# Combination, recurrence and second router as one program in periods by batch, GpSimd's products ahead of its dispatches

**Profiler page.** How to read it: one execution, slowest core, us unless ns; L and a number is a source line. 1 busy time by engine, 2 the same in 40 slices (tenths; PEclk the granted TensorE clock), 3 DMA queues, 4 the chain that set the end, 5 groups by cost and what they waited for, 6 DMA issues and landing times. The chain is left out here.

```text
span 2148.9 us, 26675 instructions
## 1 busy us (share of the span) xinstructions
PE 1584.5 (74%) x8736; PEld 1249.7 (58%) x8736; DVE 1309.4 (61%) x2674; ACT 832.3 (39%) x1438; POOL 646.5 (30%) x426
## 2 busy tenths in 40 slices
PE   5988989866988099999997012153099999999970
PEld 2434444425777088888886002143088999999960
DVE  4867676765665567777774749988233343333455
ACT  2666665633433054545442012022044444444320
POOL 4002020001144544444443744307511011111146
PEclk8989898977999599999999555555599999999985
DMA  8400000000011544444442330012212221222225
GB/s 298 157 1 1 1 0 0 1 1 30 1 39 47 211 144 146 146 146 146 146 147 89 86 110 0 0 40 86 99 61 73 89 72 48 73 80 82 61 78 162
DMA packets 116362, 171.85 MB, mean 80 GB/s; under 512 B 9912, under 2 KB 84024, under 8 KB 116032
## 3 DMA queue, kind: packets, MB, share of 16 engines
q1 hardware_dynamic: 104000, 137.37, 19.5%
q0 software_dynamic: 12288, 33.57, 4.9%
HBM read 108.73 MB, written 62.18 MB: 80 GB/s over the span
## 5 line engine op out<-in xcount | busy, mean ns | idle before, releaser
L2323 PE MATMUL ex_gp<-ex_hT,w_part 128*128 128x432 f32 x1152 | 251.5, 374 | 26.9 <-DVE ex_aT L2427 25.0
L2323 PEld LDWEIGHTS ex_gp<-ex_hT,w_part 128*128 128x128 f32 x1152 | 224.0, 197 | 42.9 <-DVE ex_aT L2427 30.9
L2076 POOL TENSOR_TENSOR w_part<-staging,w_part 128x2048 fp32r<-128x2048 f32 (+1 forms) x44 | 163.1, 3728 | 242.4 <-ACT w_part L2139 242.4
L2352 PE MATMUL ex_yp<-ex_aT,w_part 128*128 128x432 f32 x1152 | 231.4, 359 | 0.0
L2352 PEld LDWEIGHTS ex_yp<-ex_aT,w_part 128*128 128x128 f32 x1152 | 214.7, 188 | 8.9
L2381 ACT ACTIVATE ex_gp<-ex_gp 128x432 f32<-128x432 f32 x192 | 99.7, 519 | 297.6 <-PE ex_gp L2323 297.6
L2427 DVE TENSOR_TENSOR ex_aT<-ex_gp,ex_aT 128x432 fp32r<-128x432 f32 x192 | 114.0, 606 | 137.0 <-ACT ex_aT L2385 137.0
L2289 POOL TENSOR_TENSOR w_part<-staging,w_part 128x2048 fp32r<-128x2048 f32 x14 | 63.7, 4571 | 376.8 <-ACT w_part L2377 376.8
L1487 POOL DMA_INDIRECT slots<-dn_hall,put x128 | 135.2, 1056 | 135.1 <-DVEq L1796 98.1
L2183 DVE TENSOR_TENSOR ex_aT<-ex_a,ex_aT 128x512 fp32r<-128x512 f32 x92 | 160.0, 1739 | 2.3
L2121 PE MATMUL ex_dd<-w_part,ex_aT 128*128 128x256 f32 x1104 | 143.4, 286 | 1.4
(11 more groups left out here) (307 smaller groups left out, 3097.2 us busy)
## 6 DMA issues: line engine op xcount, KB each, us to landing
slots<-zero SPq DMA_DIRECT2D x70, 256.0 KB, 4.0
staging<-L_ffn_w SPq DMA_DIRECT2D x16, 1024.0 KB, 8.5
staging<-L_ffn_gate_w SPq DMA_DIRECT2D x23, 512.0 KB, 5.0
staging<-L_ffn_up_w SPq DMA_DIRECT2D x23, 512.0 KB, 6.0
staging<-L_ffn_down_w SPq DMA_DIRECT2D x23, 512.0 KB, 7.4
ex_rows<-slots SPq DMA_DIRECT2D x23, 512.0 KB, 4.0
y<-ex_ysb SPq DMA_DIRECT2D x23, 512.0 KB, 3.1
ex_rows<-slots SPq DMA_DIRECT2D x24, 432.0 KB
```

The source lines that it names most:

```text
L2076: i = pool.tensor_tensor(w_part[par][:, 1, c], staging[par][:, c], w_part[par][:, 0, c].bitcast(F32), ALU.subtract)
L2323: mm = pe.matmul(gp[f % NA][:, 0:BLK], w_part[s // NB1 % 2][:, pw, c:c + P], hT[:, ph, k, :], start=k == 0 and q == 0, stop=k == KD - 1 an ...
L2352: mm = pe.matmul(yp[j][:, 0:BLK], w[:, pw, c:c + P], aT[:, pa, k, :], start=k == 0 and q == 0, stop=k == FK - 1 and q == 2)
```

**Starting point.**

- time, median of 3: 2150.45 us (2143.38 to 2153.58)
- profiled execution: its own time, span: 2150.61 us, 2148.9 us
- VectorE busy over the span: 1309.4 us (61%)
- TensorE busy over the span: 1584.5 us (74%)
- GpSimd busy over the span: 646.5 us (30%)
- mean granted TensorE clock: 0.844

**Computes.**

```python
h = _layernorm(x) * (1 + cb) + sb
x = x + gb * _L0_ffn_ref(h, ...)        # dense expert + two of 8 routed experts
mod = (_silu(L1_c) @ L1_wmod).reshape(L1_c.shape[0], 6, 1, -1)
sa, ca, ga, sb, cb, gb = ...            # layer 1's own
h = _layernorm(x) * (1 + ca) + sa
x = x + ga * _L1_attn_ref(h, ...)       # y_t = sum over s <= t of filt_(t-s) * h_s, real part, per column
h = _layernorm(x) * (1 + cb) + sb
x = x + gb * _L1_ffn_ref(h, ...)
# _L1_ffn_ref(x):
logits = xf @ router_w.T
probs = softmax(logits)
k_probs, k_idx = top_k(probs, 2)        # normalised to sum 1
rank = position among the pairs of the same expert
keep = rank < capacity
buf = zeros((E, capacity, H)).at[flat_e, slot].add(dispatched)
out_buf = silu(buf @ w1) @ w2
return sum of the two kept outputs, weighted, + x
```

**Change tried.** The three programs become one, `middle`, in six periods. In period p VectorE works on the combination of batch p, the recurrence of batch p-1 and the router of batch p-2. GpSimd issues the gathers of batch p+1, computes the imaginary products of batch p-1 before and past the scans, and then sends the rows of batch p-3. The weighting of the first expert row, the second layer's scale and shift, and the keeping of rows are on ScalarE; the scaled and the gated row are both turned back by TensorE, and VectorE adds the gated one from PSUM. Mean and inverse deviation are computed by batch, twice for each. The first weight set of layer 1 is still loaded ahead, but is rounded and split at the start of `wide_blocks` instead of behind the router. Apart from that, the dense expert of layer 0 takes its last product by hidden slice over two PSUM banks at a time, instead of one bank after the other. In the diff, `batch_norm` is the arithmetic of `mean_and_rstd` and `route` that of the router before.

```diff
-        if stop >= 2:
-            layer_stats(nc, env, 2, [BATCH - 1])
-            experts_of(nc, A, env, 0, then=stop >= 3)
-        if stop >= 4:
-            layer_stats(nc, env, 4, [BATCH - 1])
-            experts_of(nc, A, env, 1, out)
-            return
-        store_x(nc, env, out)
-
-
-def experts_of(nc, A, env, layer, out=None, then=False):
+            attention(nc, A, env)
+        layer_stats(nc, env, 2, [BATCH - 1])
...
+def first_layer(nc, A, env):
...
+            dense_and_router(nc, A, own, 0)
...
+            gated_blocks(nc, A, own)
+        middle(nc, A, own)
...
+def second_layer(nc, A, env, out):
...
+        wide_blocks(nc, A, own)
+        last_results(nc, own, out)
...
-                        for u in range(2):
-                            bk = dd_bank()
-                            for t in range(2):
-                                for k in range(FK):
+                        pair = [dd_bank() for _ in range(2)]
+                        for k in range(FK):
+                            pe.wait_ge(a_done, gi * FK + k + 1)
+                            for u in range(2):
+                                for t in range(2):
                                     c = (2 * u + t) * P
-                                    if c == 0:
-                                        pe.wait_ge(a_done, gi * FK + k + 1)
                                     for q, (pa, pw) in enumerate(PASSES):
-                                        i = pe.matmul(bk[:, t * D:(t + 1) * D], aT[:, pa, k, c:c + P],
+                                        i = pe.matmul(pair[u][:, t * D:(t + 1) * D], aT[:, pa, k, c:c + P],
                                                       w_part[:, pw, WIN + k * D:WIN + (k + 1) * D],
-                                                      start=k == 0 and q == 0, stop=k == FK - 1 and q == 2)
-                            i.then_inc(dd_ready, 1)
+                                                      start=t == 0 and k == 0 and q == 0, stop=k == FK - 1 and q == 2,
+                                                      skip_group_check=True)
+                                if k == FK - 1:
+                                    i.then_inc(dd_ready, 1)
             sweep(pe, body)
             ranks(BATCH - 1, bank_from(BATCH))
 
@@ -2280,7 +2128,6 @@
 
...
         @block.gpsimd
         def _(pool):
-            pool.sem_inc(w_ready, 1)
...
+            round_set0(act, env, 1)
             copy_hT(0)
...
+            rest_of_set0(dve, env, 1).then_inc(w_ready, 1)
             rest_of_hT(0)
...
-def combine(nc, A, env):
+def middle(nc, A, env):
 
     with ExitStack() as st:
...
+        fills = [f for p in PERIODS for f in
+                 ([(k, (p - 2) * UB + u) for u in range(UB) for k in ("h", "gated")] if 0 <= p - 2 < BATCH else [])
+                 + ([("rec", (p - 1) * UB + u) for u in range(UB)] if 0 <= p - 1 < BATCH else [])]
+        fill_of = {f: i for i, f in enumerate(fills)}
+
+        def wait_bank_free(pe, i):
+
+            if i >= 3:
+                kind, q = fills[i - 3]
+                pe.wait_ge({"rec": x_rec, "h": kept, "gated": x2_done}[kind], q + 1)
         block = st.enter_context(nc.Block())
...
         @block.sync
         def _(sp):
             load_modulation(sp, A, m, 1)
+            load_set(sp, A, env | dict(staging=[env["staging_all"]]), 1, 0, 0, env["set0_loaded"])
...
             store_modulation(sp, env, m, 1)
+            gates = env["mod_rows"][1].ap()[:, GATE_B * D:(GATE_B + 1) * D]
+            for b in range(BATCH):
+                sp.dma_start(modb[:, b, SHIFT_A, :], gates[b:b + 1, :].to_broadcast([P, D])).then_inc(env["mod_loaded"], 16)
+            sp.wait_ge(env["mod_loaded"], 16 + 16 * BATCH)
...
+        @block.gpsimd
+        def _(pool):
+            def gather(b):
+
+                for t in range(TPB):
+                    T = b * TPB + t
+                    if b > 0:
+                        pool.wait_ge(summed, T - TPB + 1)
+                    for c in range(2):
+                        pool.indirect_dma_start(y[:, t, c, :], None, env["y0"].ap(),
+                                                bass.IndirectOffsetOnAxis(ap=get0[:, c, T:T + 1], axis=0)
+                                                ).then_inc(fetched[t], 16)
+
+            def before_scan(b):
+
+                pool.wait_ge(hT_done, (b + 1) * KD * NGB)
+                if b > 0:
+                    pool.wait_ge(y_ready, b * KD)
+                for k in range(KD):
+                    pool.tensor_tensor(r[:, k, 1, :], coef[:, 1, k, :], hT[:, k, :], ALU.mult).then_inc(pre_im, 1)
+
+            def past_scan(b):
+
+                for k in range(KD):
+                    pool.wait_ge(scanned, (b * KD + k) * 2 + 2)
+                    pool.tensor_tensor(r[:, k, 1, :], rot[:, 1, k, 0:SEQ], r[:, k, 1, :], ALU.mult).then_inc(turned_im, 1)
+
+            slots = env["slots1"].ap()
+
+            def send(b):
+
+                pool.wait_ge(routed, b + 1)
+                pool.wait_ge(kept, (b + 1) * UB)
+                for t in range(TPB):
+                    T = b * TPB + t
+                    for c in range(2):
+                        pool.indirect_dma_start(slots, bass.IndirectOffsetOnAxis(ap=put1[:, c, T:T + 1], axis=0),
+                                                hall[:, T % (2 * TPB), :], None, bounds_check=slots.shape[0] - 1,
+                                                oob_is_err=False).then_inc(sent[b % 2], 16)
+            gather(0)
+            pool.iota(order[:, :], pattern=[[-1, E]], base=E, channel_multiplier=0,
+                      allow_small_or_imprecise_dtypes=True).then_inc(const_ready, 1)
+            pool.iota(base[:, :], pattern=[[SLOTS1, E]], base=0, channel_multiplier=0,
+                      allow_small_or_imprecise_dtypes=True).then_inc(const_ready, 1)
+            pool.memset(count[:, :], 0.0).then_inc(const_ready, 1)
+            pool.wait_ge(env["zeroed"], 16 * env["zero_dmas"])
+            gather(1)
+            for p in range(1, BATCH + 3):
+                if p - 1 < BATCH:
+                    before_scan(p - 1)
+                if p - 1 < BATCH:
+                    past_scan(p - 1)
+                if 0 <= p - 3:
+                    send(p - 3)
+                if p + 1 < BATCH:
+                    gather(p + 1)
+            for i in range(2):
+                pool.wait_ge(sent[i], 16 * NT)
...
+        @block.tensor
+        def _(pe):
...
+            for p in PERIODS:
+                if 0 <= p - 1 < BATCH:
+                    turn_xn(p - 1)
+                if 0 <= p - 2:
+                    g0 = (p - 2) * NGB
+                    turn_xl(g0)
+                    turn_xl(g0 + 1)
+                    turn_back(g0)
+                    scores(g0)
+                    turn_back(g0 + 1)
+                    scores(g0 + 1)
+                if 0 <= p - 1 < BATCH:
+                    turn_y(p - 1)
+                if 0 <= p - 2:
+                    ranks(p - 2)
...
         @block.scalar
         def _(act):
...
+            def weigh(b, t):
+
+                T = b * TPB + t
+                act.wait_ge(fetched[t], 32 * (b + 1))
+                if T >= TPG:
+                    act.wait_ge(added, T - TPG + 1)
+                act.activation(s1[:, T % TPG], y[:, t, 0], ACT.Copy, scale=weight0[:, 0, T:T + 1]).then_inc(weighed, 1)
...
+            def keep(b, u):
+
+                T = b * TPB + 2 * u
+                i = fill_of["h", b * UB + u]
+                act.wait_ge(bk_ready, i + 1)
+                if T == 0:
+                    act.wait_ge(m["rows_stored"], 16)
+                if b >= 2:
+                    act.wait_ge(sent[b % 2], 16 * 2 * TPB * (b // 2))
+                at = T % (2 * TPB)
+                act.activation(hall[:, at:at + 2, :], bk[i % 3][:, :].rearrange("p (t d) -> p t d", d=D), ACT.Copy
+                               ).then_inc(kept, 1)
...
+            for p in PERIODS[1:]:
+                R, L = p - 1 < BATCH, p >= 2
+                if R:
+                    norm_recurrence(p - 1, 0)
+                    copy_hT(p - 1, 0)
+                    norm_recurrence(p - 1, 1)
+                    copy_hT(p - 1, 1)
+                if p < BATCH:
+                    for t in range(TPG):
+                        weigh(p, t)
+                if L:
+                    norm_router(p - 2, 0)
+                    copy_lT(p - 2, 0)
+                    norm_router(p - 2, 1)
+                    keep(p - 2, 0)
+                    copy_lT(p - 2, 1)
+                    keep(p - 2, 1)
+                for u in range(2):
+                    if p < BATCH:
+                        weigh(p, TPG + 2 * u)
+                        weigh(p, TPG + 2 * u + 1)
+                    if L:
+                        keep(p - 2, 2 + u)
+                if L:
+                    exponentials(p - 2)
 
         @block.vector
         def _(dve):
-            for t in range(0, NT, 2):
```

(252 more changed lines are left out.)

428 lines of the change are left out of this document (209 added, 219 removed).

**Effect.** The kernel now needs 3.2% less time.

The changed kernel takes 2079.36 us (median of 4, 2076.73 to 2080.4) against 2148.27 us (2143.38 to 2153.58): a ratio of 0.9677 with a 95% interval of 0.965 to 0.9704, 69 us less. The forecast was 2095 us within 2068 to 2128 us. The profiled execution has a span of 2078.6 us.

What follows compares the result with a forecast made beforehand. VectorE in program order was to bound the merged stages. Saving 64 us there, minus 5 for the later split, plus 6 for the dense product, gave 65 us; 55 was kept: 2095 us, range 2068 to 2128 us.

Steps and rivals of the forecast that it cites:

- VectorE, in program order, bounds the stretch: In the merged combination, recurrence and router: after the change VectorE's work, taken in program order, sets the time.
- VectorE keeps about 235 us: VectorE's work in the merged stages: 275.1 us less 40.0 us of router scale, shift and gating moved off.
- Fill, last dispatch and hand-offs, 91 us (20, 23 and 48): Added to VectorE's work: 20 us until first batch gathered, 23 us last batch's dispatch, 48 us waits over six periods.
- 326 us: Forecast length of the three merged stages: VectorE's work of about 235 us plus pipeline ends and hand-offs.
- the 64 us of gain: Forecast saving in the three merged stages: from 390.5 us down to 326 us.
- 5 us lost by splitting the first weight set later: At the start of the wide blocks: splitting the first weight set there gives back some 5 us, an estimate.
- 6 us gained by the reordered dense product: Dense expert of layer 0: new product order hides 6 us of TensorE's 20.4 us wait for hidden slices.
- 55 instead of 65 us, for waits not seen: Whole kernel: the terms sum to 65 us saved, but only 55 us is kept, for unseen waits.
- The strongest way to the other side: Merged stages: in-order queues on four engines wait across stages, periods 70 us or more, about 2180 us; slower given 0.07.

Runs made afterwards that it cites:

- run 160: Not a follow-up run: "run" is a verb here; in the changed kernel the statistics by batch execute 160 small operations, taking 31.6 us.

**Why the prediction was right, and which terms were off.**

The main cause of the 69 us: the combination, the recurrence and the second router waited on other engines one after another, and VectorE stood idle for 100.5 of 374.5 us between the first gather and the last dispatch. In one program it does 246.0 us of work in 310.8 us. Counted on VectorE, 28.0 us of what this stretch lost are work that is no longer in it (274.0 to 246.0) and 35.7 us idle time that went (100.5 to 64.8); 8.3 us come from an earlier start.

The overlap is shown by a run: with the same operations but the stages one after another the kernel took 2112.4 us, 33 us more, its stretch was 36 us longer, and VectorE was idle for 100.8 us. That VectorE's work counts in full once the stages overlap is shown too: with 96 passes added to it, 41.8 us of work, the kernel took 2118.75 us, 39 us more, at the same idle time. That the other 27 us of the 63.5 come from the work that left VectorE is not shown. With the stages apart the recurrence was 33 us shorter than in the kernel before, its barriers gone, while the router was 8 us longer with 17 us less work for VectorE; barriers and lighter work were not separated.

**VectorE, in program order, bounds the stretch.** Right: busy for 182.8 of 192 us in the periods with several batches, and added work came out about one to one. The Trainium skill, Perfetto Trace Analysis, section "Optimization Strategy", says that where the most-contended engine changes over time, interleaving the regimes may help; the 33 us between stages apart and side by side agree.

**VectorE keeps about 235 us: its 275.1 us less the router's scale, shift and gating of 40.0 us, the other differences cancelling.** Mis-sized by 11 us: it keeps 246.0 us. The weighting of the first row, which left, was 11.0 us, and a split of the first weight set, which only moved behind the stretch, 4.4 us. Against that, statistics by batch, twice for each, run 160 small operations in 31.6 us instead of 40 in 7.7 us: each works on 8 columns instead of 32 but takes 0.20 us on average instead of 0.19. The scans rose from 45.0 to 49.4 us, and the second weighting from 14.0 to 19.2 us, where they fell beside GpSimd's products (a pair of scans took 6.67 us there and 4.59 us alone).

**Fill, last dispatch and hand-offs, 91 us (20, 23 and 48).** Mis-sized the other way: VectorE was idle for 64.8 us. The opening cost 17.6 us. The end cost 38.0 us: 20.7 us for the last 16 dispatches, and before them the last batch's hand-offs, one wait of 10.1 us among them. But between the ends only 9.2 us were lost in 192 us, where about 8 us for each of six periods had been counted. So from the first gather to the last dispatch the forecast's 235 + 91 = 326 us were 15 us too many. But it took them from 390.5 us, a window that runs 16.4 us past the last dispatch, instead of from 374.1 us. The two errors cancel, and that the 64 us of gain came out as 63.5 is luck in the size, not in the mechanism.

**5 us lost by splitting the first weight set later.** It was 2.2 us by the time from the last dispatch to GpSimd's first split; no run tried it alone.

**6 us gained by the reordered dense product.** 8.3 us: with the old order put back in the changed kernel alone it took 2087.63 us, and TensorE's wait for hidden slices went from 5.6 to 20.1 us. The forecast started from TensorE's wait of 20.4 us only; VectorE had also waited for the finished product, for 25.2 us, and now waits for 2.6 us.

**55 instead of 65 us, for waits not seen.** This discount is why the forecast time came out 16 us too long: the terms add up to 65 us, the measured gain was 69 us, and what idle time there was stayed within the 91 us.

**The strongest way to the other side**, scans that wait for GpSimd so that each period takes 70 us or more, is real, and the order of GpSimd's queue keeps it away. With the dispatches ahead of the products the kernel took 2113.9 us, 35 us more: one scan in each of two periods waited 14.7 us, 29.4 us in all, for a product queued behind 16 dispatches. Even then the kernel stays 1.5% faster than before.

**What to carry to other kernels.**

When three stages follow one another and none fills an engine, split the gain before building: the work that can leave the engine that will be the limit, and that engine's idle time, which overlap can remove; here they were 28 and 36 us on VectorE's account. Test the two by runs, since equal sums can hide different stages: with the stages apart VectorE's idle time was again 100.8 us, but 25 us more of it than before lay in the router and 25 us less elsewhere. In an engine's in-order queue put first what the limiting engine waits for (two 128x1024 products, 4.65 us) and behind it what no engine waits for next (16 dispatches, 22.4 us): the wrong order cost as much as the overlap gave. Where small operations are cut by batch, count them: here 40 on 32 columns took 7.7 us, and 160 on 8 columns 31.6 us.

**What the runs showed of the hardware.**

VectorE and GpSimd slowed each other where their products met. In the changed kernel two 128x1024 products of VectorE from SBUF took 2.35 us while GpSimd had nothing to do, and 4.52 us when they started beside GpSimd's own two products, which then took 6.58 instead of 4.65 us (first the pairs that met, then those that did not):

```profile
1251.72 4.52 DVE L2709 TENSOR_TENSOR md_r<-md_coef,md_hT 128x1024 f32<-128x1024 f32 x2 [0.17 <-ACT md_hT L2586]
1251.86 6.58 POOL L2428 TENSOR_TENSOR md_r<-md_coef,md_hT 128x1024 f32<-128x1024 f32 x2
...
1308.16 4.65 POOL L2428 TENSOR_TENSOR md_r<-md_coef,md_hT 128x1024 f32<-128x1024 f32 x2 [9.01 <-ACT md_hT L2586]
...
1315.97 2.35 DVE L2709 TENSOR_TENSOR md_r<-md_coef,md_hT 128x1024 f32<-128x1024 f32 x2
```

The Trainium skill, SBUF — State Buffer, section "SBUF: two separate sides", describes an exclusive lock on a port pair that the two engines share, held for a whole instruction against an operation of VectorE with two SBUF inputs; these rows agree with it. In periods 3 and 4 GpSimd's products were over before VectorE's began, and the two were kept apart.
